# Turning W_up's raw pieces and forming their Strassen sums afterwards, in the opening of a routed-expert feed-forward kernel

### Which function is being tuned?

```python
W = weights[condition]                                  # one 64 x 64 matrix for each of 64 samples
y = jnp.einsum('bct,bcd->bdt', x, W)                    # x: (64, 64, 1024) fp32
logits = y_flat @ gate_w.T + expert_bias                # 4 experts, y_flat: (4096, 1024)
one_hot = jax.nn.one_hot(jnp.argmax(logits, axis=-1), E)
base_out = jnp.einsum('bth,oh->bto', y, W_up)           # W_up: (1024, 1024)
z = jnp.einsum('nh,erh->ner', y_flat, lora_A)           # rank 8
d = jnp.einsum('ner,ehr->neh', z, lora_B)
delta = jnp.einsum('neh,ne->nh', d, one_hot)
return x + base_out + delta
```

### What was edited?

Each row chunk c (0 to 3) of W_up's two halves gives four pieces, b11, b21, b12 and b22. They are now turned alone. VectorE forms the sums from the turned pieces: T1 = b12 - b11 (b12 copied to SBUF by ScalarE first) and T2 = b22 - T1 into SBUF, T3 = T2 - b11 over b11's bank in PSUM, T4 = b21 - T2 over b21's bank. ScalarE rounds each sum to its high part, and VectorE or GpSimd makes the low part. Raw rows of W_up have four slots in SBUF and not eight, so that a later row's load waits for an earlier row's turning. The first block's products a12, a11, s2 and s3 are split into halves by output columns. GpSimd takes the first block's seven low operands and five of the low sums. The warm-up multiplies zeros, 10 matmuls and not 33 transposes. The lora factors' low part is formed before turning. The diff, cut to its core; the lines that it removes stand in the kernel above and are left out:

```diff
         w_of, hl = {}, {}
...
+        for op in OPS:
             w_of[op] = sb("w_" + op, [P, 2, KH, WIDE if op in ROUTED else BANK], fp32r)
         lora_b_hl = sb("lora_b_hl", [P, O], fp32r)
         ident = sb("ident", [P, P], fp32)
+        zeros = sb("zeros", [P, P], fp32)
+        t_sb = sb("t_sb", [P, OH, BANK], fp32)
+        b12_sb = sb("b12_sb", [P, OH, BANK], fp32)
+        lora_b4 = sb("lora_b4", [P, OC, 4, ER], fp32)
+        lora_b_sb = sb("lora_b_sb", [P, E, OC, R], fp32)
+        router_sb = sb("router_sb", [GC, T], fp32)
...
+        w_raw = raw.enter_context(nc.sbuf_tensor("w_raw", [P, OH, T], fp32))
         raw.close()
...
+        for op in ("s1", "s4", "s3", "a22"):
             hl[op] = sb("hl_" + op, [P, 2, KH, P], fp32r)
...
+        TURNED, HIGH, LOW = 1, 2, 3
+        FORMED = 1
+        WEIGHT_OF = {"b11": "a11", "b21": "a12", "b22": "s4", 1: "s1", 2: "s2", 3: "s3", 4: "a22"}
+        BANK_OF = {("b21", 0): (bank_b, 0), ("b11", 0): (bank_y, 0), ("b12", 0): (y_ps, 1),
+                   ("b22", 0): (bank_x, 0), "gate": (bank_y, 1), ("b11", 1): (y_ps, 1),
+                   ("b21", 1): (bank_x, 1), ("b12", 1): (bank_y, 1), ("b22", 1): (bank_x, 0),
+                   ("b11", 2): (bank_y, 1), ("b12", 2): (y_ps, 0), ("b22", 2): (bank_c, 0),
+                   ("b11", 3): (y_ps, 0), ("b12", 3): (y_ps, 1), ("b22", 3): (y_ps, 1), "lora0": (bank_c, 0),
+                   "lora1": (bank_b, 0), ("b21", 2): (y_ps, 1), ("b21", 3): (y_ps, 0)}
+        LAST_TURNED = ("b21", 3)
+        FIRST_Y = [(0, 1), (0, 0), (1, 0), (1, 1), (2, 0), (3, 0), (3, 1), (2, 1)]
+        FIRST_Y_BANK = [(y_ps, 0), (y_ps, 0), (bank_x, 0), (y_ps, 0), (bank_c, 0), (bank_b, 0), (bank_c, 0), (bank_b, 0)]
+        Y_AT = {name: n + 1 for n, name in enumerate(FIRST_Y)}
+        def bank_of(name):
+            bank, n = BANK_OF[name]
             return bank[:, n, :]
+        def first_y_bank(t, h):
+            bank, n = FIRST_Y_BANK[Y_AT[t, h] - 1]
+            return bank[:, n, :]
+        def by_k(ap):
+            return ap.rearrange("q (k n) -> q k n", n=P)
+        def t_place(k, c):
+            return {1: t_sb[:, c, :], 2: b12_sb[:, c, :], 3: bank_of(("b11", c)), 4: bank_of(("b21", c))}[k]
+        def raw_slot(row):
+            return row // OH * 2 + row % 2
+        def low_sum(eng, k, c):
+            eng.wait_ge(t_stage[k][c], HIGH)
+            eng.tensor_tensor(turn_target(WEIGHT_OF[k], c, 1), by_k(t_place(k, c)),
+                              turn_target(WEIGHT_OF[k], c, 0).bitcast(fp32), ALU.subtract).then_inc(t_stage[k][c], 1)
+        def low_operand(eng, op, src, q):
+            eng.wait_ge(high[op], q + 1)
+            eng.tensor_tensor(hl[op][:, 1, :, :], by_k(src[:, :]), hl[op][:, 0, :, :].bitcast(fp32), ALU.subtract)\
+               .then_inc(low[op], 1)
...
+            def load_w_up(row):
+                c = row % OH
+                if c >= 2:
+                    for b in ("b11", "b21") if row < OH else ("b12", "b22"):
+                        sp.wait_ge(piece_stage[b][c - 2], TURNED)
+                sp.dma_start(w_raw[:, raw_slot(row), :], w_up[row * P:(row + 1) * P, :]).then_inc(w_up_loaded[row], 16)
+            load_w_up(0)
             load_w_up(4)
+            load_w_up(1)
             load_first_pair(0, 0)
             sp.dma_start(x_sb[:, 0, :], x_pairs[0]).then_inc(x_loaded[0], 16)
+            load_w_up(5)
             load_w_up(2)
...
+            load_w_up(6)
             load_first_pair(0, 1)
             sp.dma_start(x_sb[:, 1, :], x_pairs[1]).then_inc(x_loaded[1], 16)
+            load_w_up(3)
+            load_w_up(7)
+            sp.dma_start(lora_b_sb[:, :, :, :], lora_b.rearrange("e (p j) r -> p e j r", p=P)).then_inc(lora_b_loaded, 16)
+            load_first_pair(1, 0)
             sp.dma_start(x_sb[:, 2, :], x_pairs[2]).then_inc(x_loaded[2], 16)
+            load_first_pair(1, 1)
             sp.dma_start(x_sb[:, 3, :], x_pairs[3]).then_inc(x_loaded[3], 16)
...
+            low_sum(pool, 2, 0)
+            low_operand(pool, "a12", a12, 0)
+            low_operand(pool, "a11", a11, 0)
+            low_sum(pool, 2, 1)
+            add_s1(pool, 0)
+            spread_lora()
             add_s2(pool, 0)
             add_s3(pool, 0)
+            low_operand(pool, "s2", s2_sum, 0)
+            low_sum(pool, 2, 3)
             add_s4(pool, 0)
+            low_operand(pool, "s3", a21, 0)
+            low_operand(pool, "s1", s1_sum, 0)
+            low_operand(pool, "a22", a22, 0)
+            low_operand(pool, "s4", a12, 0)
+            low_sum(pool, 1, 0)
+            low_sum(pool, 1, 2)
...
+            def copy_b12(c):
+                act.wait_ge(piece_stage["b12"][c], TURNED)
+                act.activation(b12_sb[:, c, :], bank_of(("b12", c)), ACT.Copy).then_inc(piece_stage["b12"][c], 1)
+            def round_sum(k, c):
+                act.wait_ge(t_stage[k][c], FORMED)
+                act.activation(turn_target(WEIGHT_OF[k], c, 0), by_k(t_place(k, c)), ACT.Copy).then_inc(t_stage[k][c], 1)
...
+            def multiply_half(op, n, bank, fresh):
+                pe.wait_ge(low[op], 1)
+                cols = slice(QUARTER + GC, WIDE) if n else slice(0, QUARTER + GC)
+                dst = bank[:, n, 0:QUARTER] if n else bank[:, 0, 0:QUARTER + GC]
+                for k in range(KH):
+                    for a, b in ((0, 0), (0, 1), (1, 0)):
+                        mm = pe.matmul(dst, hl[op][:, a, k, :], w_of[op][:, b, k, cols],
+                                       start=(fresh and k == 0 and a + b == 0),
+                                       stop=(k == KH - 1 and a == 1), skip_group_check=not fresh)
+                if n:
+                    mm.then_inc(product_done[op], 1)
...
+                    pe.matmul(bank[:, 0:P], zeros[:, :], zeros[:, :], start=True, stop=True)
+            pe.wait_ge(zeros_done, 1)
+            warm_up(8, bank_x[:, 1, :])
+            pe.wait_ge(ident_done, 1)
+            turn("b21", 0)
+            turn("b11", 0)
             warm_up(2, bank_x[:, 1, :])
...
+            turn("b12", 0)
+            turn("b22", 0)
+            turn_gate()
+            wait_piece_read("b12", 0)
+            turn("b11", 1)
+            turn("b21", 1)
+            make_first_y(0, 1)
+            pe.wait_ge(gate_stage, LOW)
+            turn("b12", 1)
+            wait_piece_read("b22", 0)
+            turn("b22", 1)
+            wait_y_moved(0, 1)
             make_first_y(0, 0)
...
+            wait_piece_read("b12", 1)
+            turn("b11", 2)
+            wait_y_moved(0, 0)
+            turn("b12", 2)
+            turn("b22", 2)
+            wait_piece_read("b22", 1)
             make_first_y(1, 0)
...
+            wait_piece_read("b12", 2)
             make_first_y(1, 1)
...
+            wait_piece_read("b11", 0)
+            wait_pieces("b21", 0)
+            pe.wait_ge(gate_stage, LOW)
+            multiply_half("a12", 0, bank_y, True)
+            wait_y_moved(1, 1)
+            turn("b11", 3)
+            wait_piece_read("b11", 1)
+            turn("b12", 3)
+            wait_y_moved(1, 0)
+            wait_pieces("b11", 0)
+            pe.wait_ge(gate_stage, LOW)
+            multiply_half("a11", 0, bank_x, True)
+            wait_piece_read("b12", 3)
+            turn("b22", 3)
+            wait_piece_read("b22", 2)
+            turn_lora(0)
+            wait_piece_read("b21", 1)
+            wait_pieces("b11", 1)
+            multiply_half("a11", 1, bank_x, True)
+            wait_piece_read("b21", 0)
+            turn_lora(1)
+            pe.wait_ge(lora_stage[0], HIGH)
+            make_first_y(2, 0)
+            wait_piece_read("b22", 3)
+            turn("b21", 2)
+            pe.wait_ge(lora_stage[1], HIGH)
+            make_first_y(3, 0)
+            wait_sums(2, 0)
             pe.wait_ge(p1_out, 1)
...
+            multiply_half("s2", 0, bank_x, False)
+            wait_piece_read("b11", 3)
+            turn("b21", 3)
+            wait_y_moved(2, 0)
+            make_first_y(3, 1)
+            wait_sums(2, 1)
+            multiply_half("s2", 1, bank_x, False)
+            wait_piece_read("b11", 2)
+            wait_pieces("b21", 1)
+            multiply_half("a12", 1, bank_y, True)
+            wait_sums(3, 0)
             pe.wait_ge(gate_diff_low, 1)
             pe.wait_ge(u2_out, 1)
...
+            multiply_half("s3", 0, bank_x, False)
+            wait_y_moved(3, 0)
+            make_first_y(2, 1)
+            wait_sums(3, 1)
+            multiply_half("s3", 1, bank_x, False)
+            wait_piece_read("b21", 2)
+            turn_z(y_ps[:, 1, 0:P], 0, 0)
+            wait_y_moved(3, 1)
+            wait_pieces("b22", 0)
+            wait_pieces("b22", 1)
             multiply("s4", 0, bank_c, True)
+            delta11_of(0, bank_y)
+            delta12_of(0)
+            wait_y_moved(2, 1)
+            wait_sums(1, 0)
+            wait_sums(1, 1)
+            multiply("s1", 0, bank_b, True)
+            turn_second_z(0, bank_y)
```

(172 more changed lines are left out.)

434 lines of the change are left out of this document (88 added, 346 removed).

### What does the profiler show before the change?

How to read it: one execution, slowest core, us unless ns; L and a number is a source line. 1 busy time by engine, 2 the same in 40 slices (tenths; PEclk the granted TensorE clock), 3 DMA queues, 4 the chain that set the end, 5 groups by cost and what they waited for, 6 DMA issues and landing times.

```text
span 429.3 us, 8491 instructions
## 1 busy us (share of the span) xinstructions
PE 423.2 (99%) x2937; PEld 395.8 (92%) x2937; DVE 264.4 (62%) x535; ACT 134.3 (31%) x245; POOL 113.4 (26%) x92
## 2 busy tenths in 40 slices
PE   7999999999999999999999999999999999999997
PEld 7989999999999999999999999999999999999996
DVE  3997474745657475565846556584655648465583
ACT  4962423323232332322233232233322223232220
POOL 4971040503104050310505032050502205050230
DMA  7900150503114050320505032050403205050202
GB/s 263 362 1 3 45 160 24 178 26 124 56 46 155 24 176 24 115 65 32 170 24 176 11 107 85 24 177 24 174 3 104 98 24 177 24 172 5 98 2 98
DMA packets 20982, 39.24 MB, mean 91 GB/s; under 512 B 7494, under 2 KB 7750, under 8 KB 20970
## 3 DMA queue, kind: packets, MB, share of 16 engines
q1 hardware_dynamic: 16736, 24.26, 16.3%
q10 hardware_dynamic: 4234, 14.83, 10.2%
HBM read 22.30 MB, written 16.78 MB: 91 GB/s over the span
## 4 chain that ended last, share of the span: by engine, by line
PE 93%; ACT 3%; DMA 2%; DVE 1%; SPq 0%; issue 0%; DVEq 0%
PE bank_x L654 23%; PE bank_y L654 23%; PE bank_c L654 19%; PE y_ps L593 12%; PE bank_b L654 10%; DMA w_raw<-in_L_ffn_W_up_dram 2%; PE bank_y L660 1%; PE bank_x L660 1%; PE bank_b L660 1%; PE bank_c L660 1%; PE y_ps L602 1%; ACT w_s L480 1%; ACT w_a L480 1%; PE bank_y L691 1%; PE bank_y L637 1%; ACT lora_b_hl L478 0%
## 5 line engine op out<-in xcount | busy, mean ns | idle before, releaser
L274 POOL TENSOR_TENSOR s_sum<-a 128x512 f32<-128x512 f32 x15 | 19.5, 1299 | 285.9 <-ACT a L424 267.4
L831 DVE TENSOR_TENSOR hl_a<-a,hl_a 128x512 fp32r<-128x512 f32 x49 | 39.5, 806 | 41.6 <-ACT hl_a L433 41.6
L593 PE MATMUL y_ps<-cond_pair,x_sb 128*128 128x128 f32 x448 | 59.0, 275 | 0.0
L424 ACT ACTIVATE a<-y_ps 128x512 f32<-128x512 f32 x56 | 33.4, 597 | 80.1 <-PE y_ps L593 80.1
L593 PEld LDWEIGHTS y_ps<-cond_pair,x_sb 128*128 128x128 f32 x448 | 54.6, 191 | 1.3
L654 PE MATMUL bank_x<-w_a,hl_a 128*128 128x256 f32 (+1 forms) x408 | 54.2, 288 | 0.0
L654 PEld LDWEIGHTS bank_x<-w_a,hl_a 128*128 128x128 f32 x408 | 52.9, 188 | 0.4
L654 PE MATMUL bank_x<-w_s,hl_s 128*128 128x292 f32 (+1 forms) x384 | 51.8, 290 | 0.0
L654 PE MATMUL bank_y<-w_s,hl_s 128*128 128x292 f32 (+1 forms) x384 | 51.7, 290 | 0.0
L654 PE MATMUL bank_y<-w_a,hl_a 128*128 128x292 f32 (+1 forms) x384 | 51.0, 288 | 0.0
L654 PEld LDWEIGHTS bank_y<-w_s,hl_s 128*128 128x128 f32 x384 | 49.8, 189 | 0.6
(11 more groups left out here) (114 smaller groups left out, 469.6 us busy)
## 6 DMA issues: line engine op xcount, KB each, us to landing
out_dram<-x_sb SPq DMA_DIRECT2D x63, 256.0 KB, 2.0
x_sb<-in_x_dram ACTq DMA_DIRECT2D x28, 512.0 KB, 3.5
w_raw<-in_L_ffn_W_up_dram SPq DMA_DIRECT2D x8, 512.0 KB, 7.4
x_sb<-in_x_dram SPq DMA_DIRECT2D x4, 512.0 KB, 7.9
cond_pair<-in_L_cond_weights_dram SPq DMA_DIRECT2D x64, 16.0 KB, 2.6
out_dram<-x_sb SPq DMA_DIRECT2D x2, 128.0 KB, 1.9
router_sb<-in_L_ffn_lora_A_dram ACTq DMA_DIRECT2D x1, 128.0 KB
lora_b_sb<-in_L_ffn_lora_B_dram SPq DMA_DIRECT2D x1, 128.0 KB, 7.8
```

Of the source, the lines that this page charges most:

```text
L274: eng.tensor_tensor(s1_sum[:, :], a21[:, :], a22[:, :], ALU.add).then_inc(s1_added, 1)
L424: act.activation(to[:, :], y_ps[:, h, :], ACT.Copy).then_inc(y_summed, 1)
L593: mm = pe.matmul(y_ps[:, h, k * P:(k + 1) * P], x_sb[:, 2 * par + t, (h * KH + k) * P:(h * KH + k + 1) * P], cond_pair[:, 2 * par + t, :], ...
L831: dve.tensor_tensor(hl[op][:, 1, :, :], src[:, :].rearrange("q (k n) -> q k n", n=P), hl[op][:, 0, :, :].bitcast(fp32), ALU.subtract).then ...
```

### How fast was the old version?

| | |
|---|---|
| time, median of 3 | 431.17 us |
| the profiled execution's own time | 431.12 us |
| its span in the trace | 429.3 us |
| TensorE matmul busy | 423.2 us (99%) |
| VectorE busy | 264.4 us (62%) |
| ScalarE busy | 134.3 us (31%) |
| GpSimd busy | 113.4 us (26%) |
| TensorE's share of the chain that ended last | 93% |

### What was expected?

TensorE was taken to bound the whole kernel, taking turns in the opening with the engines serving it. From 431.2 us, 5.4 us of turning and about 0.4 us of shorter waits came off, nothing in the loop: 425.4 us, range 420.5 to 430.5.

### Faster or slower?

Change in run time: -0.4%.

The changed kernel takes 429.60 us (median of 20 runs, 428.07 to 431.51), the kernel before 431.14 us (median of 20, 430.99 to 432.27). The ratio is 0.996, with a 95% interval of 0.9951 to 0.9969: faster by 0.4%, or 1.5 us, where 5.8 us was forecast. Of the 20 times of the kernel before, 18 lie within 0.3 us of each other; those of the changed kernel spread over 3.4 us. Its profiled execution took 428.31 us (span 426.1 us), 1.3 us under the median. The difference of two medians therefore can't be read from one trace alone.

What follows compares the result with a forecast made beforehand.

Steps and rivals of the forecast that it cites:

- 12 turnings fewer on TensorE: Opening, on TensorE's chain: 28 turned pieces become 16, at 0.45 us each, 5.4 us less.
- About 0.4 us net of shorter waits: Opening: pieces no longer wait for subtractions, alternation with ScalarE and VectorE shrinks a little; about 0.4 us net gained.
- Nothing in the loop: Everything after block 1's first product: a loop the change leaves alone, so nothing is lost or gained there.
- Loading is no shorter: Opening loads: W_up rows arrived until 11.25 us on the old chain, and four slots make later rows wait; no size given.
- VectorE's last weights at about 39 us, two products behind them: Before block 1: some 36 us of VectorE work, then two products of 3 us and deltas; block 1 at 46 to 47 us.
- strongest rival forecast: Opening: TensorE waits for VectorE and GpSimd in turn, some 8 us in all, kernel at 433.5 us; chance of slower 0.13.

### Why was the prediction right in direction and wrong in size?

The change made the kernel faster, as forecast, by 1.5 us (431.14 to 429.60 us, ratio 0.996) and not by 5.8 us; 429.60 us lies inside the range given, 420.5 to 430.5 us. The saved work on TensorE was sized rightly; three other steps failed, each by 1.0 to 1.5 us: the waits of TensorE, which were forecast to shrink and grew, the loop, forecast to stay as it was, and the loading, for which the sum had nothing.

- **Main cause of the gain: 12 turnings fewer on TensorE. Right.** The forecast had 5.4 us: 28 pieces of W_up turned at 0.45 us each became 16. From 16 us to the start of block 1 TensorE is busy 5.2 us less. With 12 turnings put back as dummies the kernel took 434.9 us, 6.1 us more than without.
- **"About 0.4 us net of shorter waits": wrong, they are 1.05 us longer from 16 us on.** TensorE stood 0.38 us there before and 1.43 us now. Of this 0.96 us is a wait for the first routing, the choice of an expert for each sample row on VectorE. Its three small VectorE instructions took 0.90, 1.05 and 1.20 us beside GpSimd's new passes, against 0.22, 0.25 and 0.20 us before. With two of these passes held back, the last two took 0.25 and 0.20 us again and block 1 came 0.49 us earlier, counted from the s3 product. Another 0.42 us lies ahead of that product, right behind a VectorE pass on the gate weights that took 0.98 us beside a GpSimd pass and 0.29 us before; that this pass causes it is read from one trace's rows and not tested. The forecast summed VectorE's passes at their undisturbed 0.64 us and counted what GpSimd took over as free. The Trainium skill, "GPSIMD Engine Reference", section "Key points", says that GpSimd shares its SBUF interfaces with VectorE and contends with instructions of two SBUF inputs or in a two-port mode. The trace agrees: the two instructions that took 0.90 and 1.05 us read two SBUF tensors, and the passes with one input in PSUM kept their 0.69 us. The third, a cast of 1.20 us, has one input; no row shows in which mode it ran.
- **"Nothing in the loop": wrong, 1.0 us is lost there.** A block takes 25.238 us against 25.170 us, with the same instructions. The change moved buffers in SBUF: the matmuls of the product s1 take 402 ns against 398 ns. With 32 bytes of padding before four row operands a block took 25.186 us, and the matmuls of another product, s4, 399 ns and not 402 ns. So placement alone moves a block by 0.052 of the 0.068 us lost; that all of the loss is placement is the likeliest reading, and which addresses meet was not found.
- **"Loading is no shorter": seen, and priced at nothing. It costs the remaining 1.3 us.** The forecast gave VectorE 2 to 3 us of idle time while rows arrive and had no such term for TensorE. TensorE stood 0.4, 0.8, 1.5 and 1.9 us for the second pair of x rows in four traces, and block 1 followed 32.3 to 32.5 us after that pair's first use in every trace with no other edit behind it. After the 1.9 us the granted clock was 0.51 for 3.4 us, which cost 1.6 us more. The new order uses this pair from 15.6 us on, the old one from 19.5 us, and the old kernel's trace has no wait for it; 18 of its 20 times lie within 0.3 us. That isn't because its slack was large. In its trace the pair was asked for at 11.8 us and landed 7.5 us later, at 19.3 us, 0.2 us ahead of its use. Why the loads of the old order come so evenly (all eight rows of W_up asked for without a wait, where the new order lets four of them wait for turned pieces) was not tested. What is shown is that loading makes the loss. With seven eighths of four rows left unloaded and all else equal, the kernel took 427.86 us, within 0.7 us in five runs, with a clock of 1.00 throughout: 1.0 and 1.7 us under the two medians of the changed kernel. Asking for the pair earlier (430.8 us) or holding back two rows behind it (431.1 us) only moved the wait. The Trainium skill, "TensorE: Matmul & The Clock Gate", section "HAM oscillation — how this bites in real kernels", tells of a matmul kernel whose waits for loads bring the clock down to half. The trace agrees in kind, with 0.51 after a wait of 1.91 us; waits of 1.50 and 2.15 us in two other traces left it at 1.00.
- **VectorE's last weights at about 39 us, two products behind them: 2.2 us late, at no cost that the trace shows.** Block 1 came at 48.3 us and not at 46 to 47 us. The last low sum ended at 41.2 us, itself drawn out to 1.45 us beside a GpSimd pass, and the product that needs it began at 41.9 us without a wait.

The sum of the case: 5.2 us less to do, 1.05 us more standing, 1.0 us lost in the loop, 1.3 us between the profiled execution and the median. That leaves 1.85 us; the last 0.35 us lies between span and own time of the two profiled executions and was not followed up. The strongest rival forecast, 8 us of held banks and fixed orders, didn't come about: no wait of TensorE for a held bank exceeded 0.3 us.

### What carries over to other kernels?

Work taken from the binding engine in an opening moves every first use of a load forward: compare each load's landing in the trace with its new first use, and expect run-to-run spread (and at times a clock that falls) where a load becomes the last thing waited for. Work moved to GpSimd isn't free while VectorE has short instructions on the path that read SBUF; place it beside VectorE's passes from PSUM, or after them. When a change moves buffers, compare the loop's period in both traces, even where the loop's code is the same.

### What did the runs show of the hardware that was not expected?

- A VectorE instruction on 128x4 elements took 0.90 us, four times its 0.22 us, and ended with the GpSimd pass beside it; tensor reductions between two such (0.16 us each) kept their time.
- After one wait of 1.91 us came 3.4 us at half clock; waits of 1.5 us (with 32 bytes of padding) and of 2.15 us (with x's second pair asked for earlier) left it at 1.00 in their traces, so the length of a wait alone didn't decide it.
- The place of a product's operands in SBUF changed a 128x512 matmul's mean by 3 to 4 ns in 400, with no change in its instruction.
